# A fused two-layer decoder on one core: a recurrence in two token halves, and the last attention's keys and values made in other stages

**Profiler page.** One profiled execution on the slowest core, in us unless ns is written; L12 is line 12 of the kernel. 1 busy time (PEld: TensorE's weight loads), 2 busy tenths in 40 slices (PEclk: granted clock), 3 DMA queues, 4 the chain that ended last, 5 costly groups with the idle time before them and its releaser, 6 DMA issues.

```text
span 712.2 us, 14656 instructions
## 1 busy us (share of the span) xinstructions
PE 561.3 (79%) x5683; PEld 354.7 (50%) x5717; DVE 502.5 (71%) x993; ACT 379.6 (53%) x719; POOL 130.1 (18%) x210
## 2 busy tenths in 40 slices
PE   4977889886899749786578777777776869699997
PEld 3434556645676644375445433333334734255555
DVE  4373554478355678987899999999994673585555
ACT  2234557535766004283689999999995322111110
POOL 1051241041000403803011111111110011241100
PEclk9997999998799979977889999999998979899999
DMA  6600000030000000000093355555553320779941
GB/s 218 239 0 1 1 1 2 1 118 1 2 3 4 1 0 1 0 1 0 1 408 126 60 98 94 93 97 93 95 94 56 131 86 29 291 296 390 412 187 60
DMA packets 71043, 67.52 MB, mean 95 GB/s; under 512 B 60992, under 2 KB 65600, under 8 KB 66496
## 3 DMA queue, kind: packets, MB, share of 16 engines
q1 hardware_dynamic: 70208, 63.97, 29.3%
q0 software_dynamic: 768, 2.62, 1.1%
HBM read 50.58 MB, written 2.36 MB: 74 GB/s over the span
## 4 chain that ended last, share of the span: by engine, by line
PE 52%; DVE 22%; issue 11%; ACT 7%; DMA 6%; POOL 2%; SPq 0%; ACTq 0%; DVEq 0%; POOLq 0%
PE ps L480 41%; DMA ar<-ar 4%; DVE ar L1595 3%; ACT ar L1183 3%; PE ps L488 3%; PE ps L828 2%; PE ps L575 2%; DVE ar L323 2%; ACT ar L321 1%; ACT ar L1022 1%; PE ps L696 1%; POOL ar L402 1%; DMA ar<-in_ctx 1%; DVE ar L1334 1%; DVE ar L1510 1%
## 5 line engine op out<-in xcount | busy, mean ns | idle before, releaser
L480 PE MATMUL ps<-ar 128*128 128x16 f16 (+13 forms) x3898 | 322.1, 288 | 73.1 <-ACT ar L321 30.3
L480 PEld LDWEIGHTS ps<-ar 128*128 128x128 f16 (+4 forms) x3932 | 182.8, 127 | 191.1 <-issue 88.8
L1595 DVE TENSOR_REDUCE ar<-ps 128x1 f32<-128x1024 f32 x128 | 154.4, 1221 | 3.8 <-PE ps L480 2.4
L1183 ACT ACTIVATE ar<-ps,ar 128x1024 uint16<-128x1024 f32 x128 | 153.6, 1202 | 5.9 <-POOL ar L456 3.2
L1022 ACT ACTIVATE ar<-ps 128x512 f32<-128x512 f32 (+3 forms) x84 | 47.6, 604 | 38.1 <-PE ps L872 9.7
L456 POOL TENSOR_SCALAR ar<-ar 128x1 f32<-128x1 f32 x128 | 33.8, 264 | 173.3 <-DVE ar L1595 173.3
L828 PE MATMUL ps<-idb,ar 128*128 128x128 bf16 x608 | 55.3, 220 | 1.8 <-ACT ar L1183 1.5
L1068 ACT ACTIVATE ar<-ps,ar 128x128 f32<-128x128 f32 x128 | 34.7, 382 | 39.6 <-DVE ar L1360 39.6
L1360 DVE TENSOR_REDUCE ar<-ps 128x8 f32<-128x1024 f32 x16 | 19.6, 1224 | 40.6 <-PE ps L480 40.6
L472 POOL DMA_INDIRECT ar<-h_dram,toki x16 | 23.6, 1476 | 92.7 <-DVE pw L1723 60.7
L1022 ACT ACTIVATE ar<-ps,pw 128x256 f32<-128x256 f32 x16 | 7.6, 473 | 60.6 <-PE ps L480 60.6
(11 more groups left out here) (195 smaller groups left out, 774.2 us busy)
## 6 DMA issues: line engine op xcount, KB each, us to landing
ar<-in_experts SPq DMA_DIRECT2D x23, 1152.0 KB, 8.8
W<-in_experts SPq DMA_DIRECT2D x6, 1152.0 KB, 7.8
ctx_place<-in_experts SPq DMA_DIRECT2D x3, 1152.0 KB, 10.9
W<-in_w SPq DMA_DIRECT2D x1, 3264.0 KB, 11.5
ar<-in_factors SPq DMA_DIRECT2D x1, 2048.0 KB, 8.0
ar<-ar SPq DMA_TRANSPOSE x104, 2.5
xs<-in_x SPq DMA_DIRECT2D x1, 1024.0 KB, 5.7
ar<-in_ctx SPq DMA_DIRECT2D x1, 1024.0 KB, 8.6
```

The source lines that it names most:

```text
L480: return pe.matmul(o, l, r, start=start, stop=stop, **kw)
L1183: act.activation(e_u[:, n % NU, :], bank(2 * (n % 3), 2), ACT.Exp, bias=e_bi[:, n:n + 1], scale=e_sq[:, t, h:h + 1], accum_out=e_sum[:, n: ...
L1595: dve.tensor_reduce(e_nm[:, n:n + 1], bank(2 * (n % 3), 2), AX.X, ALU.max, negate=True).then_inc(S("E_nm"), 1)
```

**Timings so far.**

| | us |
|---|---|
| median of three runs | 718.43 |
| the profiled execution, its own time | 714.04 |
| its span, first to last instruction | 712.2 |
| PE busy | 561.3 (79%) |
| DVE busy | 502.5 (71%) |
| ACT busy | 379.6 (53%) |
| POOL busy | 130.1 (18%) |
| mean granted TensorE clock, share of full | 0.929 |

**Computes.**

```python
x = x + L0_attn(ln(x))            # A: latent attention, 16 heads, with rotation
x = x + L0_xattn(ln(x), ctx)      # B: cross attention, 32 heads of 8, q and k RMS-normalised
x = x + L0_ffn(ln(x))             # C: one mixed matrix, sum of 8 factors / sqrt(8) + bias
x = x + L1_attn(ln(x))            # D: gated linear recurrence
x = x + L1_xattn(ln(x), ctx)      # E: cross attention, 16 heads of 16, quantised q, k, p, v
x = x + L1_ffn(ln(x))             # F: mixture of 64 experts, 4 per token
```

```python
# D
x = round(h * 256) / 256
i = (x @ w_i) * s_i ; f = sigmoid((x @ w_f) * s_f) ; g = (x @ w_g) * s_g
i = (1 - f) * i
h[t] = f[t] * h[t-1] + i[t]              # along the 128 tokens of a block, per column
o = h * rsqrt(mean(h*h) + eps) * g_norm * g * sigmoid(g)
out = round(((o * s_o) @ w_o.T) * 256) / 256
# E, from the context alone
k = ctx @ Wk + bk ; s = max|k| / 127 per token and head ; k = round(k / s) * s
v = ctx @ Wv + bv ; s = max|v| / 127 per column over a block's tokens ... ; v = round(v / s) * s
```

**Patch.** GpSimd: the keys' bias and the first split move into stage B, the second split stands behind the `mix` additions, one fill of zeros moves behind D.

```diff
-            pool.wait_ge(S("B_x"), 2 * NT)
             pool.memset(e_k4[:, :, :, 3, :], 0.0).then_inc(S("E_0"), 1)
-            pool.wait_ge(S("E_0"), 1)
...
-            pool.wait_ge(S("E_k4"), 1)
+            pool.wait_ge(S("E_kf"), 4)
+            k = e_kf.rearrange("p (t d) -> p t d", t=NT)
+            pool.tensor_tensor(k, k, row("ek").unsqueeze(1).to_broadcast([P, NT, D]), ALU.add).then_inc(S("E_kf"), 1)
             parts = e_k4.rearrange("p t h r d -> p (t h) r d")
             rest = e_r.rearrange("p (h d) -> p h d", d=ED)
+            pool.wait_ge(S("E_k4"), 2)
+            pool.wait_ge(S("B_kM"), 8)
...
             pool.tensor_tensor(rest, e_kf.rearrange("p (h d) -> p h d", d=ED), parts[:, :, 0, :],
                                ALU.subtract).then_inc(S("E_kr"), 1)
             pool.wait_ge(S("E_kr"), 1)
             pool.tensor_scalar(parts[:, :, 1, :], rest, 1.0, None, ALU.mult).then_inc(S("E_kr"), 1)
+
+            pool.wait_ge(S("ln_row"), 3 * NT)
+            for t in range(NT):
+                pool.tensor_tensor(xs[:, t, :], xs[:, t, :], row("mix"), ALU.add).then_inc(S("xb"), 1)
+            pool.wait_ge(S("xb"), 2 * NT)
+
             pool.wait_ge(S("E_kr"), 2)
             pool.tensor_tensor(rest, rest, parts[:, :, 1, :], ALU.subtract).then_inc(S("E_kr"), 1)
             pool.wait_ge(S("E_kr"), 3)
             pool.tensor_scalar(parts[:, :, 2, :], rest, 1.0, None, ALU.mult).then_inc(S("E_kr"), 1)
             pool.wait_ge(S("E_kr"), 4)
             pool.wait_ge(S("D_x"), NT)
+            pool.memset(e_q4.rearrange("p b t h r d -> p (b t h) r d")[:, :, 3, :], 0.0).then_inc(S("E_0"), 1)
 
             pool.wait_ge(S("ln_row"), 5 * NT)
```

```diff
+            for t in range(4):
+                e_keys(t)
             to_columns(b_raw[:, 1], "B_kTP", lambda t: pe.wait_ge(S("B_n"), t + 1))
+            for t in range(4, NT):
+                e_keys(t)
             pe.wait_ge(S("B_kT"), 4)
...
...
+                if n == 0:
...
-
...
             for k in range(KT):
                 for c in range(2):
                     columns("ekv", D + k * P, D + (k + 1) * P, ctxT, c, bank(2 * k + c), "E_vP")
...
+            norm_columns(3)
...
+            def d_gate(n):
+
+                c, k, name = GATES[n]
+                if n % 6 == 0:
+                    normed(3, c)
+                if n >= 4:
+                    m = n - 4
+                    if GATES[m][2] == "wf":
+                        pe.wait_ge(S("D_g"), 4 * (m // 6) + 1 + GATES[m][1])
+                    else:
+                        pe.wait_ge(S("D_in"), 4 * (m // 6) + 1 + GATES[m][1] + 2 * (GATES[m][2] == "wg"))
+                columns(name, k * P, (k + 1) * P, hT, c, bank(4 + n % 4), "D_P")
+
+            def d_squares(c):
+                pe.wait_ge(S("D_hh"), 4 * c + 2)
+                for t in range(4 * c, 4 * c + 4):
+                    for k in range(KT):
+                        i = mm(bank(0)[:, 2 * t:2 * t + 1], d_n[:, k, tok(t)], const("one"), k == 0, k == 1)
+                i.then_inc(S("D_ssP"), 1)
+
+            def d_stream(t):
+
+                return bank(2 + t // 2)[:, (t % 2) * D:(t % 2) * D + D] if t < 4 else bank(t)[:, 0:D]
+
+            def d_out(c):
+                pe.wait_ge(S("D_hh"), 4 * c + 4)
+                for t in range(4 * c, 4 * c + 4):
+                    for k in range(KT):
+                        i = mm(d_stream(t), d_f[:, k, tok(t)], w("wo", k), k == 0, k == 1)
+                    i.then_inc(S("D_oP"), 1)
+
+            for n in range(6 + 4):
+                d_gate(n)
+            d_squares(0)
+            for n in range(6 + 4, 6 + 6):
+                d_gate(n)
+            d_out(0)
+            d_squares(1)
+            pe.wait_ge(S("D_in"), 8)
```

```diff
+            norm_sd(2)
+            act.wait_ge(S("B_x"), 2 * NT)
             e_zero(0, 0)
-            act.wait_ge(S("D_ms"), 1)
-            act.activation(d_r[:, 1, :], d_r[:, 0, :], ACT.Sqrt, bias=eps[:, 0:1]).then_inc(S("D_sd"), 1)
+            norm_T(2)
             e_zero(0, 1)
...
+            e_value_columns(0)
+            norm_sd(3)
+            for n in range(1, 4):
+                e_value_columns(n)
...
+            act.wait_ge(S("D_r"), 1)
+            act.activation(d_r[:, 1, :], d_r[:, 0, :], ACT.Sqrt, bias=eps[:, 0:1]).then_inc(S("D_y"), 1)
+            act.wait_ge(S("D_r"), 2)
+            for t in range(NT):
+                act.wait_ge(S("D_oP"), t + 1)
+                if t >= 2:
+                    act.wait_ge(S("D_x"), t - 1)
+                o = bank(2 + t // 2)[:, (t % 2) * D:(t % 2) * D + D] if t < 4 else bank(t)[:, 0:D]
+                act.activation(d_y[:, t % 2, :], o, ACT.Identity, bias=eps[:, 2:3],
+                               scale=d_r[:, 2, t:t + 1]).then_inc(S("D_y"), 1)
+            norm_sd(4)
             e_zero(1, 1)
-
-            norm_sd(4)
```

```diff
-                        i = dve.tensor_scalar(hrow[:, t, :], hrow[:, t, :], 256.0, MAGIC, ALU.mult, ALU.add)
-                    link(i)
-                    for t in range(NT):
-                        dve.tensor_scalar(hrow[:, t, :], hrow[:, t, :], MAGIC, 1.0 / 256, ALU.subtract,
-                                          ALU.mult).then_inc(S("ln_row"), 1)
+                        dve.tensor_scalar(hrow[:, t, :], hrow[:, t, :], MAGIC8, MAGIC8, ALU.add,
...
+                if m in (0, 1):
+                    dve.wait_ge(S("E_kf"), 5)
+                    link(dve.tensor_reduce(e_kt[:, 0, r], k, AX.X, ALU.max, apply_absolute_value=True))
+                elif m in (2, 3):
+                    link(dve.tensor_scalar(e_kt[:, 1, r], e_kt[:, 0, r], 1.0 / 127, 1e-8, ALU.mult, ALU.max))
+                    link(dve.reciprocal(e_kt[:, 2, r], e_kt[:, 1, r]))
+                elif m in (4, 5):
+                    link(dve.tensor_tensor(k, k, over(2), ALU.mult))
+                elif m in (6, 7):
+                    link(dve.tensor_scalar(e_kf[:, v], e_kf[:, v], MAGIC, MAGIC, ALU.add, ALU.subtract))
+                elif m in (8, 9):
+                    link(dve.tensor_tensor(k, k, over(1), ALU.mult))
+                elif m in (10, 11):
...
                                          ALU.add).then_inc(S("C_x"), 1)
+                if t:
+                    norm_stats("C_x", t - 1)
```

It then quantises the values directly behind norm 3 (text unchanged), and goes on:

```diff
+            def d_input(n):
...
+                dve.scalar_tensor_tensor(d_i[:, k, v], bank(4 + n % 4), bcol_("si", k), d_n[:, k, v], ALU.mult, ALU.mult)
+                link(dve.memset(d_f[:, k, v].rearrange("p (b n) -> p b n", n=P)[:, :, 0:1], 0.0))
...
+                link(dve.tensor_tensor_scan(d_h[:, k, v], d_f[:, k, v], d_i[:, k, v], 0.0, ALU.mult, ALU.add))
...
+            dve.wait_ge(S("E_kr"), 4)
+            for c in range(2):
+                d_input(6 * c + 1)
+                d_input(6 * c + 3)
+                d_output_gate(6 * c + 4)
+                d_output_gate(6 * c + 5)
+                d_rows(c)
...
+            dve.reciprocal(d_r[:, 2, :], d_r[:, 1, :]).then_inc(S("D_r"), 1)
+            for t in range(NT):
+                dve.wait_ge(S("D_y"), t + 2)
+                dve.scalar_tensor_tensor(xs[:, t, :], d_y[:, t % 2, :], MAGIC8, xs[:, t, :], ALU.subtract, ALU.add)
+                if t:
+                    norm_stats("D_x", t - 1)
```

More of the change, by code:

```diff
@@ L27 @@
 MAGIC = 12582912.0
+MAGIC8 = MAGIC / 256
 LN255 = 5.541263545158426
@@ L183, in program @@
         b_o = take(2 * P, shape="p (b n) -> p b n", b=2)
-        place[0] += 3 * KT * TOK
+        E_KF = place[0]
+        e_kf = take(NT * D)
+        e_k4 = take(NT * 1024, BF16, "p (t h r d) -> p t h r d", t=NT, h=EH, r=4)
+        e_r = b_kT.rearrange("p k n -> p (k n)")
+        e_kt = b_sq.rearrange("p s d -> p (s d)")[:, 0:3 * NT * EH].rearrange("p (s n) -> p s n", s=3)
         fac = take(8 * 512, shape="p (r n) -> p r n", r=8)
@@ L194, in program @@
         d_h = take(KT * TOK, shape="p (k n) -> p k n", k=KT)
-        d_sc = take(8)
-        d_r = take(3 * NT, shape="p (s n) -> p s n", s=3)
-        d_y = take(2 * D, shape="p (s n) -> p s n", s=2)
         NU = 4
@@ L201, in program @@
         e_k4T = take(8 * TOK, BF16, "p (i n) -> p i n", i=8)
-        e_q4T = take(2 * 8 * TOK, BF16, "p (s i n) -> p s i n", s=2, i=8)
         e_v = take(NT * D, F16, "p (t d) -> p t d", t=NT)
@@ L208, in program @@
         e_tm = take(3 * NT * EH, shape="p (s n) -> p s n", s=3)
-        e_sv = take(6)
         e_nm = take(NT * EH)
@@ L278, in program @@
         PLACES_AT = (1, 3, 5)
+        GATES = [(c, k, name) for c in range(2) for k, name in ((0, "wf"), (0, "wi"), (1, "wf"), (1, "wi"), (0, "wg"),
+                                                                (1, "wg"))]
         units = [("shared", t) for t in range(NT)] + [("experts", g) for g in range(NG)]
@@ L1110, in _, with e_key_rows @@
             b_root(0)
+            def e_key_rows(b):
+                act.wait_ge(S("E_kP"), b + 1)
+                copy(e_kf[:, 2 * D * b:2 * D * b + 2 * D], bank(4 + b), "E_kf")
+            e_key_rows(0)
+            e_key_rows(1)
```

(21 more changed lines are left out.)

195 lines of the change are left out of this document (80 added, 115 removed).

**After the run.** The kernel now needs 3.6% less time.

The changed kernel takes 691.67 us (median of 4 runs, 690.73 to 692.64); the kernel before, run in turn with it, takes 718.9 (716.31 to 719.96). The ratio is 0.9644 [0.9607, 0.968], a gain of 27.2 us. The forecast was 695.7, with a range of 686 to 703.

A forecast was written before the change was run, and what follows sets the result against it. Taking TensorE and VectorE to alternate between B's loop and norm 4, it summed +1.8 us to the loop's end, gates 7.6 earlier, xs twenty, norm 4's rows 22.7; off the 718.4 median that gave 695.7, range 686 to 703.

The forecast's parts named there:

- C: Stage between B's loop and the gates: gates start at 260.1, not 267.7, 7.6 us earlier, +-2.
- D: Gates to complete xs: TensorE needs 32.3 us to the second half's sums; xs complete at 299.3, twenty us earlier.
- What bounds the kernel: TensorE bounds the cross attention loop, VectorE 284 to 320 us; between them the two take turns.
- B's head: Start of B: added key products and ScalarE's two copies cost +0.3 us (bounds -1.3 to +1.4).
- B's loop: Cross attention loop: key steps cost +0.3 us over twelve turns, GpSimd's lock on VectorE +1.2 (bounds 0 to +4).
- Norm 4: Behind D: from complete xs to the norm's rows 3.2 us instead of 5.9; rows start at 302.5, 22.7 earlier.
- The sum: Whole kernel: 714.0 - 22.7 = 691.3 us for the profiled execution, 695.7 for the median.
- Rival 1: TensorE stays warm over the squares and in B's head: 5 us less, 690.5; chance 0.17.
- Rival 2: GpSimd locks VectorE for its whole recorded time, in the loop and ahead of the gates: 699.3 us; chance 0.14.
- Rival 3: Keys not hidden in B's loop: each of 12 turns 0.6 us longer, 703; chance 0.08.
- Rival 4: New waits hold TensorE's clock at 1.2 GHz from 241 us on: slower, 731 us; chance 0.04.
- Rival 5: The change does nothing that shows, as TensorE fills what VectorE frees: 714 to 718 us; chance 0.02.

The follow-up runs named there:

- e1: The kernel before with only the norm edits (statistics of norms 3 and 4 tile by tile, one rounding pass in norm 3): 711.75 us beside 718.18.
- e5: The changed kernel with D's output scaled, rounded and added by three VectorE operations per tile: 692.84 us.
- e3: The changed kernel with GpSimd's first split (subtraction and cast beside B's loop) cut into four pieces each: 689.65 us.
- e4: The changed kernel with D's recurrence over all 1024 tokens at once instead of in halves: 698.16 us.
- e2: The changed kernel with VectorE's two-column operations on the scales moved ahead of C's additions: 691.55 us.
- e8: The changed kernel, unchanged, timed again in five rounds beside the kernel before: 689.95 us, ratio 0.9637.
- e0: The kernel before, unchanged, profiled once more: 719.33 us.
- e6: The changed kernel with the keys' quantisation taken out of B's loop to behind norm 3, GpSimd's splits behind it: 710.31 us.

**Why the forecast was right, and where it was not.**

The direction, the place and the size of the gain were right, but that the sum is so close is in part luck: two terms missed in opposite directions, C by +3.0 us and D by -5.1.

- **What bounds the kernel.** Right. With TensorE and VectorE taking turns, each us taken off the alternation between C and norm 4 counted: e1 and e5 give back what their operations take on VectorE, and e3 shows that 12 turns hide the key steps but for 0.2 us.
- **B's head.** Forecast +0.3, measured 0 to 0.1: ScalarE's table load started 1.0 us later, and took the place of the 0.9 that ScalarE had waited for the first scores; the first exponential was 0.1 late. Four tiles of keys didn't keep TensorE's clock up; the first scores took 2.09 us for 32 instructions, as long as before.
- **B's loop.** Forecast +0.3 for the steps and +1.2 for the lock; measured 0.2 and 1.5 (e3). The rows fit the working: the first addition was let go at 227.8, at the end of the subtraction (227.62), the second at 231.5 or less, 3.5 to 3.8 us into a cast recorded to 233.09. The reading of the old scans, 2.15 us of work in a recorded 5.83, is borne out by e4, where two took 4.47 us with GpSimd at rest.
- **C.** Here a step failed. The gates were forecast for 260.1 and came at 264.45 - 1.38 = 263.1. The working let VectorE's statistics and root go ahead of the lock and only the rows wait for it, until 255. The split did end there (256.66 - 1.38 = 255.3). But the two-column operations stood ahead of the aggregates, so that aggregates, root and reciprocal came behind the lock as well: 1.6 us. And the transposes of norm 3 ran at the low clock: 1.4 us more than the 0.7 that I gave to them behind the rounding. e2 gave the first back, and in its execution the second too (2.9 together). Whether TensorE's wait, now 3 us, brings the low clock on is open: in e3 the gates came 0.7 us behind the rounding with the same wait.
- **D.** The term for TensorE was too large: forecast 32.3 us from the first gate to the last squares, measured 292.25 - 264.45 = 27.8. Gates were priced rightly (17.45 + 3.68 = 21.1), squares were 3.7 and not 6.6, half a projection 3.62 and not 4.6. I had taken both from rows at the falling clock, in a stretch without any wait to bring it down; the clock was 1.00 throughout. An output tile took 0.63 us, not 0.76, because ScalarE's passes kept ahead and additions and statistics follow each other at 0.33, where I had used the addition's recorded 0.42. D in all: 34.1 for 39.2. The half scans, 1.22 (forecast 1.1), VectorE waiting in the second half ([2.19 <-ACT]) and the value steps under the gates were right.
- **Norm 4.** From the end of xs to its rows 3.6 us, forecast 3.2. The last tile's statistics, 0.3 us, had dropped out of the sum: 292.4 + 1.1 + 6.1 is 299.6, the end with them, and 299.3 and the 3.2 behind it both leave them out. Behind the rows, the way to E's loop was 1.1 us shorter than in the profile before, and 0.6 in e8; nothing of it was in the forecast. It goes with the clock of E's first eight products, before and changed:

```profile
329.13 3.18 PE L480 MATMUL ps<-W,hT 128*128 128x256 f32 x8
...
306.12 1.97 PE L490 MATMUL ps<-W,hT 128*128 128x256 f32 x8
```

  They took 3.01 us in e0 and 2.15 in e8, but 3.07 and 3.14 in e2 and e3, whose way to E's loop was as long as before (32.48 and 32.52). So this 1.1 us can't be counted as the change's own.
- **The sum.** -22.7 + 3.0 (C) - 5.1 (D) + 0.4 - 1.1 = -25.5 (25.6 unrounded), with the head's and loop's small differences already in the gates' position. That the profiled execution took 691.34, and the working said 691.3 for it, is chance: its untouched A and E were 2.7 us longer than in the profile before, which hid that the touched stretch had gained 2.9 us more than forecast.
- **From a profile to the median.** I took the gain from one execution and put it on the median. e0 showed that this is sound for the touched stretch, 211.1 and 211.5 us in executions that lay 5.3 us apart. Of the 27.2 us between the medians 25.6 are placed, 1.1 of them by the clock behind norm 4; the rest is within what A and E vary by.

**The rivals.** Rival 1 was half true: TensorE stayed warm over the squares (worth 2.9 us) and not in B's head. Its total of 690.5 is nearer than 695.7, but without C's miss the kernel would have been faster than either. Rival 2 was true at one of its two places. In the loop VectorE was let go before the cast's recorded end; ahead of the gates it waited for the whole of it. Rival 3 fell: e3 shows 0.2 us for all twelve key steps. Rival 4, the low clock, came in the transposes of norm 2 (3.65 us, not 1.91), where the wait for `xb` hid it, and in those of norm 3; the gates behind them ran at 1.75 us each. Rival 5 fell.

**The rule on the lock.** What the rows of the changed kernel and of e6 show is that GpSimd's cast and a scalar operation of VectorE from SBUF to SBUF exclude each other for all of the cast's 5.4 us, even at two columns (4.21 us against 0.17 in e1), while an addition of two SBUF operands was let go some 3.6 us into it. The Trainium skill ("SBUF — State Buffer", Who interferes with whom) says that `tensor_scalar` can enter a mode that takes the shared ports, and that whoever issues first then holds them for the whole instruction. The trace agrees for scalar operations (4.21 us until the cast's end). For two SBUF inputs, the measurement decides: let go early beside the cast, held to the end beside the subtraction.

**What to carry to other kernels.**

Before a long GpSimd instruction is moved, list every VectorE operation that can fall beside it, the tiny ones too: one on two columns can hold a whole norm for 4 us. Cut GpSimd's instruction in pieces, move the small operations, or give the cast to ScalarE, which did it in 1.9 us instead of 5.4. And price TensorE's work in a new place by the waits ahead of it there, not by the row of the old place: squares cost 3.7 us behind running gates and 7.0 behind a wait of 3.8. And when an operation is seen to wait long, look whether the work behind it had to wait for something else anyway: of the 13.9 us of waits in e6 at most 1.7 counted.
